# Two transformer rounds on eight cores: the opening loads on one queue, other dummy work for TensorE, and new orders and banks

### What is the reference?

```python
def attn_a(x, w_q, w_k, w_v, w_o):                 # causal, 16 heads of 64, 256 tokens, width 128
    q, k, v = (einsum('bsd,hqd->bhsq', x, w) for w in (w_q, w_k, w_v))
    scores = einsum('bhsq,bhtq->bhst', q, k)
    masked = where(causal, -inf, scores)
    out = einsum('bhst,bhtv->bhsv', softmax(masked / 8), v)
    return einsum('bsf,df->bsd', cat(out), w_o)

def attn_b(X, Wq, Wk, Wv, Wpost):                  # not causal
    attn = softmax(einsum('bshe,bthe->bsth', X @ Wq, (X @ Wk) / 8), axis=2)
    return X + gelu(attn_times_V) @ Wpost

def ffn(x, Wr, Wg, Wu, Wd, Sg, Su, Sd):            # 16 experts of 64, the best 2 per token, one shared
    shared = silu(xf @ Sg) * (xf @ Su) @ Sd
    probs = softmax(xf @ Wr); keep the top 2 as cw
    routed = sum over experts of (silu(xf @ wg) * (xf @ wu) @ wd) * c[:, None]
    return routed + shared

x = x + attn_a(layernorm(x), ...)
x = x + ffn(layernorm(x), ...)
x = x + attn_b(layernorm(x), ...)
x = x + ffn(layernorm(x), ...)
return x                                            # x is (16, 256, 128) float32
```

### Which lines change?

The diff does four things. The six pieces of the first attention weights and both batches' tokens are all loaded on SyncE's queue, in the order tokens 0, pieces 0, 1, 4, 5, 2, tokens 1, piece 3; ScalarE issues none. A dummy is now a matmul of a zeroed bfloat16 tile, 256 columns wide, instead of a float32 transpose of the identity, 128 wide. It waits for VectorE's memset of that tile instead of for GpSimd's identity; the identity is waited for at the end of each `fill`. The list has `fill:25` and `fill:4`, both before the tokens' transposes, and none after the first `qk`. Last, the orders of all four engines and all banks are different from there to the end of the kernel: the words are the same, their places are not. No other step is added or left out, and the arithmetic of the steps is the same.

```diff
     "pe": """
-        fill:31 x_t:0=0 qk:1=1 qk:3=2 fill:6 qk:0=3 qk:2=4 scores:0=5,6 scores:1=7,1 scores:2=3,0 scores:3=4,5 v:1=2
-        v:2=6 qk:4=1 qk:5=4 v:3=5 qk:7=2 v:0=6 x_t:1=7 turn:0=0 qk:6=4 turn:3=3 turn:2=0 scores:5=7,1 scores:4=5,4
+        fill:25 fill:4 x_t:0=2 qk:0=4 qk:1=7 qk:2=2 scores:0=6,4 scores:1=1,5 scores:2=7,3 qk:3=6 v:2=0 v:0=1 v:1=5
+        v:3=2 qk:4=4 turn:1=7 turn:0=3 scores:3=6,0 scores:4=5,4 qk:5=7 qk:6=2 qk:7=1 turn:3=0 x_t:1=7 turn:2=5
...
-        gate_up:33=1 down:26 spread:29=6 spread:31=3 down:23 spread:30=7 spread:28=0 spread:33=2 down:27=1
-        gate_up:35=7 down:30 spread:35=0 gate_up:34=4 spread:32=6 spread:34=5 down:31 down:33 down:29 down:32 down:28
-        down:34 down:35""",
+        spread:31=5 spread:32=6 gate_up:33=2 down:34 gate_up:35=0 spread:35=3 spread:33=6 down:30 down:29 down:32
+        down:33 spread:28=4 down:31 down:35 down:28""",
     "act": """
-        x_full:0 a_hi:0 x_hi:0 a_hi:1 a_hi:4 qk_hi:1 a_hi:2 qk_hi:0 a_hi:5 qk_hi:2 a_hi:3 qk_hi:3 exp:0 exp:1 exp:3
+        x_full:0 a_hi:0 x_hi:0 a_hi:1 qk_hi:0 qk_hi:1 a_hi:4 qk_hi:2 a_hi:5 exp:0 exp:1 a_hi:2 take_v:2 exp:2 qk_hi:3
...
     "dve": """
-        stats:0 eps:0 norm:0 a_lo:4 a_lo:1 x_lo:0 a_lo:2 a_lo:5 max:0 max:1 stats:1 max:3 eps:1 max:6 rec:0 max:7
+        stats:0 eps:0 norm:0 x_lo:0 a_lo:0 a_lo:1 a_lo:4 max:0 max:1 a_lo:5 max:2 max:3 rec:1 max:5 rec:0 a_lo:2 max:4
...
+        idle = sb("idle", [P, SEQ], BF16)
...
+        idle_made = sem("idle_made")
...
         @block.sync
         def _(eng):
             eng.dma_start(x_flat[:, 0:TILES * P], x_in[0]).then_inc(loaded_x[0], 16)
-            for j in (4, 5, 3):
+            for j in (0, 1, 4, 5, 2):
                 load_piece(eng, j)
             eng.dma_start(x_flat[:, TILES * P:2 * TILES * P], x_in[1]).then_inc(loaded_x[1], 16)
+            load_piece(eng, 3)
...
         @block.scalar
         def _(eng):
-            for j in (0, 1, 2):
-                load_piece(eng, j)
             eng.wait_ge(consts, IDENT)
...
         @block.tensor
         def _(eng):
-            eng.wait_ge(consts, IDENT)
+            eng.wait_ge(idle_made, 1)
 
             def fill(count):
 
                 for _ in range(count):
-                    eng.transpose(banks[7][:, 0:P], ident[:, :], ident[:, :])
+                    eng.matmul(banks[7][:, 0:SEQ], idle[:, 0:P], idle[:, :], start=True, stop=True)
+                eng.wait_ge(consts, IDENT)
...
         @block.vector
         def _(eng):
+            eng.memset(idle[:, :], 0.0).then_inc(idle_made, 1)
             links = [0]
```

More of the change, by code:

```diff
@@ L42 @@
     "pe": """
-        fill:31 x_t:0=0 qk:1=1 qk:3=2 fill:6 qk:0=3 qk:2=4 scores:0=5,6 scores:1=7,1 scores:2=3,0 scores:3=4,5 v:1=2
-        v:2=6 qk:4=1 qk:5=4 v:3=5 qk:7=2 v:0=6 x_t:1=7 turn:0=0 qk:6=4 turn:3=3 turn:2=0 scores:5=7,1 scores:4=5,4
-        turn:1=0 v:6=1 qk:9=6 turn:5=5 qk:8=4 qk:10=0 turn:4=3 turn:7=7 turn:6=2 av:0=1 scores:6=4,7 scores:7=2,3
-        scores:8=5,1 scores:9=7,6 turn:8=3 turn:11=2 qk:12=0 turn:10=3 av:2=4 av:1=6 av:3=7 turn:13=4 turn:9=5
-        qk:11=2 out:0=6 out:3 out:1 turn:12=5 v:5=7 turn:15=3 out:2 turn:14=0 scores:11=4,1 scores:12=5,2
@@ L48 @@
[L48 to L67, removed]
@@ L68 @@
-        spread:19=3 spread:20=5 spread:23=6 out:28 out:26 spread:22=7 out:29 gate_up:24=2 gate_up:22=5 gate_up:26=1
-        gate_up:25=3 down:21=4 spread:26=0 x_t:7=5 down:18 spread:25=2 spread:24=6 down:19 logits:3=5 gate_up:27=6
-        gate_up:28=1 gate_up:30=7 down:20 gate_up:29=3 down:24 down:22 gate_up:32=5 gate_up:31=2 cw_t:3=0 down:25
-        gate_up:33=1 down:26 spread:29=6 spread:31=3 down:23 spread:30=7 spread:28=0 spread:33=2 down:27=1
-        gate_up:35=7 down:30 spread:35=0 gate_up:34=4 spread:32=6 spread:34=5 down:31 down:33 down:29 down:32 down:28
@@ L73 @@
-        down:34 down:35""",
-    "act": """
-        x_full:0 a_hi:0 x_hi:0 a_hi:1 a_hi:4 qk_hi:1 a_hi:2 qk_hi:0 a_hi:5 qk_hi:2 a_hi:3 qk_hi:3 exp:0 exp:1 exp:3
[L76 to L91, removed]
@@ L92 @@
-    "dve": """
-        stats:0 eps:0 norm:0 a_lo:4 a_lo:1 x_lo:0 a_lo:2 a_lo:5 max:0 max:1 stats:1 max:3 eps:1 max:6 rec:0 max:7
[L94 to L104, removed]
-        stats:3 eps:3 weigh:2 weigh:6 weigh:1 norm:3 weigh:7 hidden:8 weigh:8 x_lo:3 add:2 stats:4 router:1.0
-        router:1.1 hidden:9 eps:4 router:1.2 router:1.3 router:1.4 router:1.5 hidden:10 norm:4 hidden:11 router:1.6
-        router:1.7 cw_split:1.0 cw_split:1.1 hidden:13 cw_split:1.2 b_lo:0.1 x_lo:4 hidden:15 hidden:12 weigh:10
-        hidden:14 weigh:15 weigh:11 weigh:13 qk_lo:17 hidden:17 qk_lo:16 qk_lo:18 max:35 hidden:16 max:33 weigh:12
-        max:32 weigh:17 max:37 rec:33 max:34 qk_lo:19 qk_lo:20 rec:32 rec:35 weigh:14 weigh:16 max:36 max:38 rec:37
-        rec:34 max:41 max:40 max:39 take_turn:32 add:3 stats:5 eps:5 qk_lo:21 rec:38 take_turn:35 norm:5 take_turn:34
-        rec:36 rec:41 qk_lo:22 take_turn:33 rec:40 take_turn:37 max:43 x_lo:5 max:42 rec:39 max:44 max:45 qk_lo:23
-        take_turn:38 take_turn:36 qk_lo:24 rec:44 rec:43 qk_lo:25 rec:42 qk_lo:26 rec:45 max:46 take_turn:39 max:49
-        max:47 max:48 take_turn:41 take_turn:45 qk_lo:27 take_turn:40 rec:46 take_turn:43 max:53 take_turn:44 rec:49
-        max:52 rec:47 max:55 max:51 max:50 rec:48 max:54 take_turn:42 take_turn:47 rec:51 rec:55 rec:52 rec:50
-        take_turn:46 qk_lo:28 rec:53 rec:54 qk_lo:29 qk_lo:30 max:56 take_turn:50 take_turn:54 max:59 max:57
-        take_turn:48 max:58 take_turn:49 qk_lo:31 rec:59 take_turn:51 take_turn:55 take_turn:53 add:4 take_turn:52
-        rec:58 stats:6 eps:6 max:60 max:61 norm:6 rec:60 rec:57 max:63 max:62 rec:61 x_lo:6 rec:56 rec:62
-        take_turn:59 take_turn:57 router:2.0 router:2.1 rec:63 router:2.2 take_turn:60 take_turn:58 router:2.3
-        take_turn:61 router:2.4 take_turn:63 router:2.5 router:2.6 take_turn:56 router:2.7 take_turn:62 hidden:19
-        cw_split:2.0 hidden:18 cw_split:2.1 cw_split:2.2 hidden:20 hidden:21 weigh:20 weigh:21 weigh:19 hidden:23
-        add:5 stats:7 eps:7 hidden:22 norm:7 hidden:24 weigh:23 x_lo:7 weigh:24 hidden:26 router:3.0 weigh:22
-        hidden:25 router:3.1 weigh:25 weigh:26 router:3.2 router:3.3 router:3.4 hidden:28 hidden:27 router:3.5
-        router:3.6 router:3.7 cw_split:3.1 hidden:29 cw_split:3.0 cw_split:3.2 hidden:30 hidden:31 hidden:33 weigh:30
-        weigh:28 add:6 weigh:29 hidden:32 weigh:33 weigh:31 hidden:35 weigh:35 weigh:32 hidden:34 weigh:34 add:7""",
@@ L125 @@
-    "pool": """
-        const:0 const:1 pow:0 scale:0 pow:1 scale:3 scale:2 scale:1 scale:7 scale:5 scale:6 scale:4 scale:8 scale:11
-        scale:10 scale:9 scale:13 scale:12 scale:14 scale:15 const:2 scale:17 scale:16 scale:18 scale:19 scale:22
-        scale:23 const:3 b_low:2.0 pow:2 scale:20 scale:25 scale:21 scale:24 scale:28 scale:31 scale:27 scale:30
-        scale:26 scale:29 b_low:2.1 pow:3 pow:4 scale:33 scale:32 scale:35 scale:37 scale:34 pow:5 scale:36 scale:38
-        scale:39 scale:40 scale:43 scale:44 scale:42 scale:41 scale:45 residual:4 scale:49 scale:47 scale:46 scale:48
-        scale:50 scale:55 scale:52 scale:51 scale:54 scale:53 residual:5 scale:59 pow:6 scale:58 scale:57 scale:60
-        scale:61 scale:62 scale:63 scale:56 pow:7""",
+        fill:25 fill:4 x_t:0=2 qk:0=4 qk:1=7 qk:2=2 scores:0=6,4 scores:1=1,5 scores:2=7,3 qk:3=6 v:2=0 v:0=1 v:1=5
@@ new lines @@
+        v:3=2 qk:4=4 turn:1=7 turn:0=3 scores:3=6,0 scores:4=5,4 qk:5=7 qk:6=2 qk:7=1 turn:3=0 x_t:1=7 turn:2=5
+        scores:5=6,3 scores:6=2,4 av:1=5 turn:4=0 turn:5=7 qk:9=6 qk:8=1 turn:7=0 turn:6=3 scores:7=4,5 av:2=6 av:0=7
+        av:3=3 turn:11=2 qk:10=5 v:6=0 turn:9=2 scores:8=6,7 scores:9=4,3 turn:13=1 turn:10=7 qk:13=2 qk:11=5 turn:14=4
+        turn:8=0 qk:12=7 v:5=4 turn:15=1 turn:12=5 scores:10=0,6 av:5=3 av:4=1 av:7=5 av:6=6 scores:11=0,7
+        scores:12=5,2 turn:17=6 out:0=4 turn:16=0 out:2 out:3 turn:21=7 out:1 out:4 out:6 out:7 v:7=5 out:5 turn:18=3
@@ new lines @@
+        v:4=6 turn:20=0 turn:22=2 turn:19=3 qk:15=4 qk:14=5 turn:23=1 scores:15=6,0 scores:13=5,4 x_t:2=2 av:10=3
+        av:8=6 av:11=1 av:9=3 scores:14=6,5 turn:24=3 out:9=7 gate_up:1=2 out:11 logits:0=1 out:8 gate_up:3=4 turn:31=5
+        gate_up:5=1 turn:30=3 gate_up:0=5 out:10 turn:25=6 gate_up:2=2 gate_up:4=0 turn:29=4 gate_up:7=3 turn:27=2
+        cw_t:0=6 turn:26=1 gate_up:6=5 turn:28=6 spread:4=1 av:12=2 av:15=0 av:13=1 av:14=4 spread:7=3 spread:1=2
+        out:15 spread:3=4 spread:5=6 spread:6=0 out:14 out:13 out:12 gate_up:8=0 spread:2=5 down:1=1 spread:8=3 down:4
@@ new lines @@
+        down:5 down:7 down:0 down:6 x_t:3=7 down:3 down:8 down:2 logits:1=4 gate_up:9=0 gate_up:10=3 gate_up:11=2
+        gate_up:12=4 x_t:4=5 gate_up:13=7 gate_up:15=0 gate_up:14=2 qk:17=1 qk:16=7 qk:18=3 cw_t:1=4 gate_up:17=6 v:8=5
+        spread:15=2 spread:14=7 spread:13=0 spread:17=4 gate_up:16=1 scores:16=5,6 spread:16=4 spread:12=2 down:14=0
```

(75 more changed lines are left out.)

### Where does the old version spend its time?

How to read it: one execution, slowest core, us unless ns; L and a number is a source line. 1 busy time by engine, 2 the same in 40 slices (tenths; PEclk the granted TensorE clock), 3 DMA queues, 4 the chain that set the end, 5 groups by cost and what they waited for, 6 DMA issues and landing times.

```text
span 192.2 us, 5041 instructions; the slowest of 8 cores (190.8 to 192.2 us)
## 1 busy us (share of the span) xinstructions
PE 186.2 (97%) x1637; PEld 166.2 (86%) x1637; DVE 151.4 (79%) x536; ACT 132.3 (69%) x424; POOL 81.1 (42%) x122
## 2 busy tenths in 40 slices
PE   6999999999999989999999999999999999999994
PEld 6888897897968988999999988788799697999994
DVE  0369878879998795789999898897499889478681
ACT  3289999999987934024799867799986672853320
POOL 5104776688971862110028265737912780010000
PEclk9999999999999999999999999999999999999999
DMA  5903094370000000000000000000000000000010
GB/s 142 209 31 107 18 334 105 131 232 6 0 2 3 0 0 5 0 3 0 0 3 2 5 0 0 3 0 0 3 2 3 2 0 3 0 3 0 2 30 28
DMA packets 2617, 6.82 MB, mean 35 GB/s; under 512 B 416, under 2 KB 928, under 8 KB 2464
## 3 DMA queue, kind: packets, MB, share of 16 engines
q1 hardware_dynamic: 2160, 5.71, 10.2%
q10 hardware_dynamic: 432, 0.79, 1.6%
HBM read 6.23 MB, written 0.26 MB: 34 GB/s over the span
## 4 chain that ended last, share of the span: by engine, by line
PE 79%; issue 9%; DVE 5%; POOL 3%; ACT 1%; POOLq 0%; DVEq 0%
PE bank L682 13%; PE bank L721 12%; PE bank L694 11%; PE bank L708 10%; PE bank L613 9%; PE bank L615 8%; PE bank L614 8%; PE bank L610 4%; POOL probs L483 3%; PE bank L659 2%; PE bank L773 2%; DVE probs_t L888 1%; PE bank L635 1%; DVE xn L845 1%; ACT probs L555 1%
## 5 line engine op out<-in xcount | busy, mean ns | idle before, releaser
L483 POOL TENSOR_TENSOR probs<-probs,rec 128x512 f32<-128x512 f32 x32 | 32.5, 1040 | 31.2 <-DVE rec L881 31.1
L488 POOL TENSOR_TENSOR probs<-probs,rec 128x128 f32<-128x128 f32 x64 | 33.4, 551 | 26.0 <-DVE rec L881 25.9
L888 DVE COPY probs_t<-bank 128x384 f32<-128x384 f32 (+1 forms) x64 | 38.3, 615 | 5.4 <-PE bank L694 5.3
L555 ACT ACTIVATE probs<-bank,negmax 128x256 f32<-128x256 f32 x64 | 29.7, 485 | 5.9 <-DVE negmax L866 5.2
L694 PE MATMUL bank<-ident,probs 128*128 128x128 f32 x224 | 32.2, 276 | 0.5 <-DVE probs_t L888 0.5
L555 ACT ACTIVATE probs<-probs,negmax 128x128 f32<-128x128 f32 x64 | 28.4, 453 | 1.4 <-DVE negmax L874 1.4
L694 PEld LDWEIGHTS bank<-ident,probs 128*128 128x128 f32 x224 | 25.2, 141 | 4.5 <-issue 1.7
L708 PE MATMUL bank<-probs_t,values 128*64 128x256 f32 (+1 forms) x256 | 26.6, 357 | 0.1
L595 ACT ACTIVATE silu_s<-bank 128x256 f32<-128x256 f32 x31 | 11.4, 384 | 20.1 <-DVE raw_e L977 11.3
L708 PEld LDWEIGHTS bank<-probs_t,values 128*64 128x64 f32 x256 | 16.8, 137 | 8.2 <-issue 1.2
L866 DVE TENSOR_REDUCE negmax<-bank 128x2 f32<-128x512 f32 x32 | 20.8, 679 | 2.5 <-PE bank L682 2.5
(11 more groups left out here) (109 smaller groups left out, 446.7 us busy)
## 6 DMA issues: line engine op xcount, KB each, us to landing
raw_w<-in_attn_b SPq DMA_DIRECT2D x3, 512.0 KB, 5.3
raw_e<-in_experts SPq DMA_DIRECT2D x1, 1152.0 KB, 6.3
raw_w<-in_attn_a ACTq DMA_DIRECT2D x3, 256.0 KB, 6.6
raw_w<-in_attn_a SPq DMA_DIRECT2D x3, 256.0 KB, 8.0
raw_e<-in_experts SPq DMA_DIRECT2D x1, 576.0 KB, 5.5
raw_o<-in_attn_a SPq DMA_DIRECT2D x1, 512.0 KB, 4.2
raw_o<-in_attn_b SPq DMA_DIRECT2D x1, 512.0 KB, 6.3
x<-in_x SPq DMA_DIRECT2D x2, 128.0 KB, 6.3
```

The lines of the kernel that those rows point to most:

```text
L483: last = eng.tensor_tensor(probs[:, h % PROBS, :, :], probs[:, h % PROBS, :, :], rec[:, h % PROBS, :].unsqueeze(2).to_broadcast([P, TILES, ...
L488: last = eng.tensor_tensor(part, part, rec[:, h % PROBS, t:t + 1].to_broadcast([P, (t + 1) * P]), ALU.mult)
L555: last = eng.activation(probs[:, h % PROBS, t, 0:keys], scored, ACT.Exp, scale=-1.0 if causal else 1.0, bias=negmax[:, h % PROBS, t:t + 1] ...
L888: eng.tensor_copy(probs_t[:, h % TURNS, 0:cols], bank_of("turn", h)[:, 0:cols]).then_inc(turn_taken, 1)
```

### How fast was the old version?

| what | value |
|---|---|
| time, median of 3 runs | 195.27 us (193.86 to 195.28) |
| profiled execution: span of its slowest core, core 7 | 192.2 us (cores 190.8 to 192.2); the page gives no time of its own for this execution |
| PE busy | 186.2 us, 97% |
| DVE, ACT, POOL busy | 79%, 69%, 42% |
| the chain that ended last | PE 79%, issue 9%, DVE 5%, POOL 3%, ACT 1% |
| the tokens' first transposes on core 7, start | 7.82 us |
| first `qk` matmul on core 7, start | 8.68 us |
| last matmul of core 7, end | about 189.6 us |

### Did it help?

The kernel now needs 9.9% more time.

The change makes the kernel slower by a tenth: 213.73 us (median of 4, 213.55 to 220.78) against 194.56 us (median of 4, 193.43 to 195.28), a ratio of 1.0995 with a 95% interval of 1.0903 to 1.1086. An execution is as slow as its slowest core, and the cores' spans come in two kinds, one near 192 us at a granted TensorE clock of 1.00 and one near 211 us at a mean clock of 0.858 (in the execution of 220.78 us four cores had a mean clock of 0.83 and took 216 to 219 us). For the kernel after it is 12 of 16 pairs.

A forecast was written before the change was run, and what follows sets the result against it. The prediction took TensorE to bound the kernel; earlier transposes (1.0 to 1.9 us) and six dropped dummies (0.65 to 0.82) summed to about 2 us, less 0.2 for gaps, giving 193.4 us, range 191.7 to 195.3.

The forecast's parts named there:

- The six dummies in the middle go too: Between the first qk matmuls: dropping the six old dummies there was to gain 0.65 to 0.82 us.
- The transposes start 1.0 to 1.9 us sooner: In the opening: the tokens' transposes were to start at 5.9 to 6.9 us instead of 7.8 to 8.0.
- the forecast 3.3 to 3.9: In the opening: tokens, going alone at first, were to land at 3.3 to 3.9 us, against 4.91 on the slowest core.
- the 5.9 to 6.9 of the forecast: In the opening: predicted start of the tokens' transposes in us, after normalised tokens at 5.7 to 6.3 and dummies ending by 6.9.
- The reshuffled rest is worth nothing: After the opening: the new orders of the remaining work were to bring no gain that could be read.
- 0.2 us given back: Before the first turned heads: a 0.2 us loss for gaps, with three pairs less of work ahead of them.
- the forecast gain of 2 us: Whole kernel: 1.0 to 1.9 us from earlier transposes plus 0.65 to 0.82 from the six dummies, about 2 us.
- The rival that was named: Attention stages: new order makes TensorE wait on softmax by 3 us, ending at 196.5 us; slower by over 1% given 0.08.

### Why was the prediction wrong?

**The main cause.** The change took away six dummies, 0.65 us of work whose result nobody reads, from between the first eight and the next matmuls of real data. Without that break the granted TensorE clock falls to 0.81 for 160 us on most pairs of cores, on both cores of a pair at once, 4 to 5 us after the first `qk` matmul. Six dummies put back at that place in the new kernel, and nothing else but the bank that the dummies fill, gave 194.28 us where the changed kernel takes 213.73, and low clocks on 0 of 40 pairs of cores instead of 12 of 16. The bank isn't the reason, for with six dummies into the same bank but at the head the kernel took 214.18 us. Over the four kernels without the six or a pause in that place (the changed kernel, the old order with the new dummies, the new order with 31 identity transposes, six more dummies at the head) it was 55 of 80 pairs, and at least one in each of 20 executions; over the four with a break (the kernel before, the new loads alone, the six put back, the bare pause), 5 of 200.

**"The six dummies in the middle go too", 0.65 to 0.82 us gained: the step that failed.** The forecast took them for dead weight, since the profile before shows a granted clock of 1.00 around them. That 1.00 was what they helped to keep. The kernel before, with the new dummies and without the six, took 212.81 us, so neither the new orders nor the loads were needed for the loss. With six dummies more, but at the head, the new kernel took 214.18 us: neither a later start nor more dummies helped, only a break in the real work. An idle pause in the same place (196.71 us) also kept the clock from 0.81, on all 16 pairs.

**What the low clock costs.** From the first `qk` to the end a core needs 183.5 us at the full clock (cores left at 1.00 in the new order without the six, where no weight piece was waited for) and 203.8 us with the fall, 20.3 us more. That is less than the 30 us (160 times 0.19) that a time wholly in proportion to the clock would give, in part because a 512-column pass goes from 0.23 to 0.26 us only, 13% and not 23%, and because 1.6 us of waits vanish. With 13% on everything it would be some 18 us by estimate, so other matmuls lose more: 24 products of the probabilities and the values take 2.52 us instead of 2.10, 20% more.

**"The transposes start 1.0 to 1.9 us sooner": mis-sized.** The tokens land at 2.81 to 3.68 us, as early as the forecast 3.3 to 3.9 or earlier. (The forecast took 3.97 us for the earliest core before; it was core 6, at 3.60.) But the normalising that was to take 0.60 us takes 1.47 to 1.59 on every core in the new order, where GpSimd's memset of `select` runs beside it (4.83 to 5.78 us on core 7). GpSimd's order had been changed as well: this memset came before the first `root` and now comes right after it. With the old order and the new loads it takes 0.60 us on all cores. That the memset is the reason is read from this overlap and wasn't tried by itself. And the 29 dummies start at 1.06 us instead of near 0.9 and take 4.84 to 6.22 us, so on several cores they, and not the tokens, still hold the transposes; on core 7 these start at 7.12 us, later than the 5.9 to 6.9 of the forecast. The first `qk` starts at 7.10 to 8.09 us against 7.33 to 8.68: 0.5 us sooner on average (7.49 against 7.98), and 0.6 for the last core.

**"The reshuffled rest is worth nothing", 0.2 us given back: mis-sized.** From the first `qk` to the end, the old order with its six takes 183.5 us, and the new order takes 184.4 with them and 183.5 without. The new order is slower by about 0.9 us at the full clock, which is as much as taking the six away gives back. The forecast looked for the 0.2 us ahead of the first turned heads (where the new list has two `qk` steps and one `scores` step less, not three pairs), but no wait shows there. On the kernel with the six put back these are PE's waits after 20 us (total, times, longest):

```profile
PE bank L753 <- DVE cw_parts L965: 0.9, 1, 0.9
PE bank L614 <- ACT probs L555: 0.5, 1, 0.5
PE bank L683 <- DVE probs_t L890: 0.2, 1, 0.2
```

They come to 1.6 us, where the kernel before had 1.2; the longest is for the router's result before `cw_t`. So even with the clock held, the forecast gain of 2 us wasn't there. The new kernel with the six measures the same as the kernel before (0.9998), and the cores at 1.00 in the changed kernel span 192.0 us in the median, against 191.6 for the kernel before.

**The rival that was named** had TensorE waiting on softmax, for 3 us. That wasn't it: PE's waits after 20 us are none in the changed kernel. The rival that should have been there is a clock that the forecast took as given. The Trainium skill, in "TensorE: Matmul & The Clock Gate", Part 1, describes a peak-current limit that takes a die to 13/16 of the clock once three of its cores run dense matmuls, and holds it while the load lasts. The value agrees with the traces (0.81, where 13/16 is 0.8125). The extent and the condition differ here, and the measurement decides: the fall comes by pairs of cores, sometimes one pair of four. The kernel before does the same work on all eight cores, with TensorE 97% busy on the slowest, and 100 of its 104 pairs do not fall to 0.81. In the changed kernel the clock is back at 172 us, while TensorE works on to the end. The same section says that all-zero operands don't bring the limit about. No run here tests that on the real work; as for the dummies, zeros (213.73 us) and identity transposes (214.29 us) gave the fall alike where the break was missing.

**What stays open.** Why the break works isn't shown. In the profiled executions of the kernels without the six, all seven pairs that fell had two cores whose first `qk` started within 0.4 us of each other (by each core's own zero), neither with a pause behind it. Nine pairs did not fall. Three of them belong to the old order with the new dummies, and each of their six cores had waited 0.87 to 1.24 us for a weight piece after the fourth `qk` matmul: they had a break after all. Of the six in the new order, three pairs started 1.1 to 1.4 us apart, in two of the others one core had waited 0.2 or 0.4 us for a weight piece after the eighth matmul, and in the last one core took 0.3 us longer than the rest over its first twelve. That suggests that two cores that step up together matter, and that a break on one of them can be enough, but no run set either on purpose. Nor was it tried how short a break may be. It is open, too, why the kernel before falls in 4 of 26 executions in spite of its six; none of these has a trace.

### What carries over to other kernels?

Dummy matmuls among the real ones may be what holds the granted clock (here six of them, 0.65 us long, were worth 19 us), so read them as part of the clock and not as idle work, and before taking one away ask what stretch of unbroken real work it leaves at the start. After every change to the opening, look at the granted clock of all cores in several executions, since one profile can miss a fall that comes in some executions only. When the busy time of the bounding engine grows with no new work while all the others rest more, look at its clock before its waits.
